# Second cross-attention: leading sums of odd pairs ahead of the turn of the next maximum, their remainder sums behind the spread

### What does this kernel compute?

```python
scale = DIM_HEAD ** (-0.5)
xn = layer_norm(x, g_x, b_x)
ln = layer_norm(latents, g_l, b_l)
q = jnp.einsum('bnd,de->bne', ln, Wq)
kv_in = jnp.concatenate([xn, ln], axis=1)
kv = jnp.einsum('bnd,de->bne', kv_in, Wkv)
k, v = jnp.split(kv, 2, axis=-1)
...
q = q * scale
sim = jnp.einsum('bhid,bhjd->bhij', q, k)
...
attn = jax.nn.softmax(sim, axis=-1)
out = jnp.einsum('bhij,bhjd->bhid', attn, v)
out = out.transpose(0, 2, 1, 3).reshape(b, m, INNER)
out = jnp.einsum('bne,ed->bnd', out, Wout)
return layer_norm(out, g_o, b_o)
```

### What does the change do?

On TensorE, the 18 leading products of each odd pair (except the last pair) go ahead of the turn of the next maxima; the 9 remainder products stay behind the spread and now precede the scores in one piece. The six clock-keeping products of the first round (three calls, each of which the trace shows as two products) are gone, and the wait for the keys' copy out of the shared bank is for all units. On ScalarE the odd pair's normalisation goes ahead of the rounding of the next odd pair. On VectorE the odd pair's reciprocal goes from between the two maxima to behind the masks.

```diff
@@ cross1_vector
             masked_group(j, 0)
             masked_group(j, 1)
+            weigh_invert(v, k, w, 2 * j - 3)
         top_of(j, 0)
-        if j >= 2:
-            weigh_invert(v, k, w, 2 * j - 3)
         top_of(j, 1)
@@ cross1_scalar
         if j < CHUNKS:
             first_masked(j)
+        if j >= 2:
+            weigh_normalise(a, k, w, ended + 1)
         weigh_lead(a, w, cross1_pair(c, second), second)
         if j >= 2:
-            weigh_normalise(a, k, w, ended + 1)
             copy_sums(ended, 2)
@@ cross1_tensor
-        split = SECOND_CHUNK_AFTER if j == 2 else LAST_SCORES_AFTER
         if j >= 2:
-            weigh_sums(pe, k, w, ended + 1, range(0, split))
+            weigh_sums_of_rest(pe, k, w, ended + 1)
         if j < CHUNKS:
             scores(j, range(1, GROUPS9))
-        if j >= 2:
-            weigh_sums(pe, k, w, ended + 1, range(split, K9))
         weigh_sums_of_lead(pe, k, w, first)
         if j < CHUNKS - 1:
             scores(j + 1, range(1))
         weigh_sums_of_rest(pe, k, w, first)
         if j == 1:
-            pe.wait_ge(k.p1.taken, KEY_UNITS - 1)
-            keep_clock(pe, k, k.psC, 3)
+            pe.wait_ge(k.p1.taken, KEY_UNITS)
         if j < CHUNKS:
+            weigh_sums_of_lead(pe, k, w, first + 1)
             turn_top(j)
```

More of the change, by code:

```diff
@@ L1130 @@
 SCORE_BANKS = 2
-LAST_SCORES_AFTER, SECOND_CHUNK_AFTER = 4, 7
 VALUES_AFTER, TURN_AFTER = 3, 6
```

### Where does the old version spend its time?

One profiled execution on the slowest core, in us unless ns is written; L12 is line 12 of the kernel. 1 busy time (PEld: TensorE's weight loads), 2 busy tenths in 40 slices (PEclk: granted clock), 3 DMA queues, 4 the chain that ended last, 5 costly groups with the idle time before them and its releaser, 6 DMA issues.

```text
span 262.1 us, 6317 instructions; the slowest of 8 cores (259.1 to 262.1 us)
## 1 busy us (share of the span) xinstructions
PE 238.9 (91%) x2671; PEld 182.0 (69%) x2671; DVE 159.3 (61%) x314; ACT 123.1 (47%) x205; POOL 67.2 (26%) x56
## 2 busy tenths in 40 slices
PE   0499989999998999899999998979989999999994
PEld 0495868988997654565664686969779877765552
DVE  0897899978772139775113568888886045364232
ACT  1163533546696578546141425644747342472210
POOL 1005727758433210000085000708270000000000
PEclk9999999999999999999999999999999999999999
DMA  5994789996606499422808940000089999970000
GB/s 78 320 327 159 178 238 273 266 258 216 203 3 220 168 274 348 174 54 110 316 6 244 315 198 3 3 3 3 1 250 307 322 361 328 350 295 0 3 0 10
DMA packets 9772, 47.05 MB, mean 180 GB/s; under 512 B 1552, under 2 KB 1936, under 8 KB 6800
## 3 DMA queue, kind: packets, MB, share of 16 engines
q1 hardware_dynamic: 9744, 46.65, 56.6%
HBM read 42.39 MB, written 0.07 MB: 162 GB/s over the span
## 4 chain that ended last, share of the span: by engine, by line
PE 64%; DVE 19%; ACT 7%; issue 6%; DMA 2%; DVEq 0%; ACTq 0%
PE psA L1107 5%; PE psE L92 3%; PE psE L1678 3%; PE psF L74 3%; ACT workspace L260 3%; DVE workspace L1215 3%; PE psF L75 2%; PE psF L76 2%; DMA raw<-in_ctx 2%; PE psE L83 2%; PE psB L74 2%; PE psA L74 2%; PE psB L107 2%; PE psE L114 2%; PE psA L75 2%
## 5 line engine op out<-in xcount | busy, mean ns | idle before, releaser
L273 POOL TENSOR_TENSOR pl<-workspace,ph 128x1152 fp32r<-128x1152 f32 x6 | 16.0, 2680 | 37.0 <-ACT ph L267 37.0
L74 PE MATMUL psF<-ctx_hi,ph 128*128 128x258 f32 x68 | 20.5, 301 | 0.9 <-DVE pl L273 0.9
L75 PE MATMUL psF<-ctx_lo,ph 128*128 128x258 f32 x68 | 19.2, 283 | 0.0
L76 PE MATMUL psF<-ctx_hi,pl 128*128 128x258 f32 x68 | 19.2, 283 | 0.0
L260 ACT ACTIVATE turned<-turned 128x1024 f32<-128x1024 f32 x8 | 8.5, 1061 | 13.4 <-DVE turned L511 13.4
L1215 DVE TENSOR_REDUCE workspace<-workspace 128x128 f32<-128x1152 f32 x6 | 13.3, 2229 | 1.7 <-ACT workspace L1276 1.3
L74 PEld LDWEIGHTS psF<-ctx_hi,ph 128*128 128x128 f32 x68 | 12.8, 189 | 1.5 <-DVE pl L273 1.1
L1039 POOL TENSOR_TENSOR slot_b<-slot_b,workspace 128x2048 f32<-128x2048 f32 x1 | 4.6, 4561 | 36.0 <-DMA slot_b<-in_f_w 36.0
L500 DVE TENSOR_TENSOR workspace<-psA,workspace 128x1024 f32<-128x1024 f32 x10 | 11.9, 1219 | 3.0 <-PE psA L76 3.0
L75 PEld LDWEIGHTS psF<-ctx_lo,ph 128*128 128x128 f32 x68 | 12.9, 190 | 0.0
L76 PEld LDWEIGHTS psF<-ctx_hi,pl 128*128 128x128 f32 x68 | 12.9, 189 | 0.0
(11 more groups left out here) (464 smaller groups left out, 676.9 us busy)
## 6 DMA issues: line engine op xcount, KB each, us to landing
workspace<-workspace SPq DMA_DIRECT2D x32, 128.0 KB, 2.9
turned_e<-in_e SPq DMA_DIRECT2D x3, 768.0 KB, 9.0
probs_e<-in_e SPq DMA_DIRECT2D x3, 768.0 KB, 16.3
rows_e<-in_e SPq DMA_DIRECT2D x3, 768.0 KB, 21.6
slot_b<-in_f_w SPq DMA_DIRECT2D x2, 1024.0 KB, 7.5
probs_h<-in_f_h SPq DMA_DIRECT2D x2, 1024.0 KB, 8.6
rows_h<-in_f_h SPq DMA_DIRECT2D x2, 1024.0 KB, 14.6
weights_e<-in_e SPq DMA_DIRECT2D x2, 768.0 KB, 13.0
```

Of the source, the lines that this page charges most:

```text
L74: pe.matmul(out, lh, rh, start=start, stop=False)
L75: pe.matmul(out, lh, rl, start=False, stop=False)
L76: return pe.matmul(out, ll, rh, start=False, stop=stop)
L273: engine.tensor_tensor(w.pl[e % 2][:, 0:w.tiles, :], pr, w.ph[e % 2][:, 0:w.tiles, :].bitcast(F32), ALU.subtract).then_inc(w.rested, 1)
```

### What were the times without the change?

| | |
|---|---|
| time, median of 3 runs | 264.15 us (263.92 to 264.52) |
| the profiled execution's own time | 263.9 us |
| its span on the slowest core | 262.1 us |
| TensorE matmuls busy | 238.9 us (91%) |
| VectorE busy | 159.3 us (61%) |
| ScalarE busy | 123.1 us (47%) |
| GpSimd busy | 67.2 us (26%) |
| TensorE busy from 172 to 182 us | 9.24 us |
| TensorE busy from 202 to 212 us | 10.00 us |

### What was expected?

TensorE and VectorE were taken to bound the kernel together. A lag of 0.4 us in the first round, grown to 1.4 us by the second turn and carried on, was summed to +1.2 us: 265.4 us, range 264.3 to 266.4.

### Faster or slower?

Change in run time: +1.3%.

| | before | after |
|---|---|---|
| time, median | 264.52 us (263.92 to 265.79, 5 runs) | 267.98 us (267.29 to 269.64, 5 runs) |
| ratio after to before, 95% interval | | 1.0129 (1.01 to 1.0157) |
| the profiled execution's own time | 263.9 us | 267.29 us |
| its span on the slowest core | 262.1 us | 265.5 us |

A forecast was written before the change was run, and what follows sets the result against it.

The forecast's parts named there:

- The first round, 0.4 us late: First round: the moved products start where the clock-keeping ones did, about 169.75, and the turn comes about 0.4 us late.
- The second round, 1.0 us more: Up to the second turn, 2.2 us of products come in and 0.7 us vanish: about 1.4 us late, near 184.3.
- The third round, no more lag: In the third round both orders need about the same time, so the lag of 1.4 us stays.
- the sum: The forecast's total over all rounds and the last stretch: +1.2 us, for 265.4 us.
- Standing still was priced as lost time only: Behind the second spread TensorE stands about 1.5 us before mask-dependent scores; in the last round it awaits the next pair.
- The way to the other side: In middle rounds VectorE's tops end last, no 1.4 us lag, 0.83 us plus idle time gained: 263.2 us; faster 0.10.

### Why was the prediction wrong?

The direction was right, the time was not: 265.4 us with a range of 264.3 to 266.4 was forecast, and 267.98 us was measured, 3.4 us over the kernel before instead of 1.2.

The main cause of the measured outcome has two parts. The first is the order of the work: the 18 leading products of each odd pair stand ahead of the turn of the next maxima, and the slot behind the spread, from which they came, is left empty while TensorE waits 1.67 us for VectorE's first mask, where it waited 0.24 us before. That is 1.45 us on every core. It was shown on cores with a full clock (52.9 us for 51.4, from VectorE's first subtraction of the maxima to its sum of the two output halves), and again with throwaway products in the waits, on 16 of 16 cores. It takes both, the emptied slot and the next pair's products ahead of the turn: with only the first odd pair moved the wait was the same 1.67 us, and the second round took 11.18 us on a full clock, for 11.28 before.

The second is TensorE's clock: behind the two new stretches of standing still (1.67 and 1.69 us) it fell to 0.50, 1.2 GHz, on about half of the cores each time (7 and 8 of 16), at 1.5 and 1.3 us a fall. The slowest of eight cores sets the time. In the profiled execution it had both falls, and in all five executions of the first comparison its mean clock was 0.981 to 0.994, where one fall alone makes 0.994 (a lower clock in earlier stages can add to it).

With ten throwaway products in each stretch no core of 16 fell, and the kernel stood at 1.0058 of the kernel before, and without them, on the same chip, at 1.0115. The intervals of these two ratios touch (1.003 to 1.0085 and 1.0082 to 1.0147), and the medians differ by 0.6 us only, so that the falls' part of the whole time is less certain than their part of the stage. The Trainium skill, TensorE: Matmul & The Clock Gate, "HAM oscillation — how this bites in real kernels", tells of a kernel in which waits for DMA of about 3 to 5 us between bursts of products brought the lower clock back at every burst. The traces here agree that a wait can bring it, and differ in the size: 1.67 us was enough, though only on 7 of 16 cores.

Point by point:

- **The first round, 0.4 us late: right.** The products were to take the place of the clock-keeping ones and to end behind VectorE's maximum. Measured 0.34 us. With the first odd pair alone moved, this was the whole cost, 0.3 us on a full clock.
- **The second round, 1.0 us more: right.** The prediction took the lag from 0.4 to 1.4 us there. Measured 1.07 us on a full clock. With the first round left alone and only the later pairs moved, it was 1.8 us: then 18 products came in ahead of the second turn, and none had gone from behind the spread before it.
- **The third round, no more lag: right**, 0.04 us. Behind it the sum takes 1.2 us from a lag of 1.4 without saying where the 0.2 us are won back, and they were not: from the last round's spread maxima to the output sum it was 18.11 for 18.10 us. So the sum was 0.25 us short for the order of work.
- **Standing still was priced as lost time only: this step failed.** The prediction foresaw "about 1.5 us of standing still" and TensorE waiting for the next pair, and charged nothing for what the engine's clock does behind such a stretch. The order of the work accounts for 1.45 of the 3.4 us, so some 1.9 us are left for this, an estimate by difference; on a second chip the throwaway products took 1.5 us off by the ratios and 0.6 us by the medians. The hint lay in the code: the six products that the change removes are there to keep the clock. With these alone taken out of the kernel before, and no work moved, TensorE stood still for 1.59 us ahead of the turn, and on four of eight cores the clock fell to 0.50 and the second round took 12.0 to 12.4 us for 11.3.
- **The way to the other side, a gain of about 1 us to 263.2 us: did not come.** It needed VectorE's maxima to end last in the middle rounds. In the second round VectorE waited 1.64 us for the turn on a full clock and 3.20 us behind a fall, for 0.53 us before. With the first odd pair alone moved its condition did hold (TensorE waited 0.76 us for the maximum), and then only 0.1 of the first round's 0.36 us was won back.

What stays open is which cores fall in an execution, as the same core of the same kernel fell in one and not in another, and how much of the 3.4 us of the whole time the falls make.

### What carries over to other kernels?

Products moved ahead of a point of the chain that all wait for must fit into idle time that is there; look also at the slot they leave, as work taken out from ahead of a wait for another engine shortens nothing. Price a new wait of TensorE twice, as time and as a possible fall of its clock on some core, and remember that the slowest of eight cores sets the time: a fall that half of the cores have is likely to be paid by one of them. Read the clock by stage and by core, not as the mean of the span: here the mean of the slowest core was 0.983 while the clock was half for some three microseconds, twice.

### What did the hardware show that was not expected?

A stretch of standing still of 1.67 us was followed by a clock of 0.50 from 178 us to past 181 us. It isn't certain: 7 of 16 cores fell behind that stretch and 9 did not, with the same instructions. Behind the second stretch, of 1.69 to 1.71 us, 8 of 16 fell, but only 1 of 8 in the kernel in which the later odd pairs alone were moved and the clock-keeping products stayed. With the clock-keeping products alone taken out, standing still for about 1.6 us gave 4 of 8, and the 0.9 us in the kernel before gave none of 8.

The same fall costs differently by what ends last: 1.5 us in the changed kernel's second round, 0.7 to 1.1 us in the kernel before without its clock-keeping products, and 0.5 us with only the first odd pair moved, where TensorE had 0.76 us to spare.

There was a second kind of lower clock, on another pattern. In the kernel before without its clock-keeping products, the windows of core 0 in the last stretch, two microseconds each, show 0.81, with TensorE never idle:

```profile
204.00:206.00 2.00, 2.00 (x19) 2.00 (x17) 1.68 (x2) 0.81 (x2) 0.00 (x0) 0.93 1.00 341
206.00:208.00 2.00, 2.00 (x19) 1.86 (x19) 0.17 (x1) 1.02 (x3) 0.00 (x0) 0.81 1.02 315
208.00:210.00 2.00, 2.00 (x27) 1.92 (x26) 0.00 (x0) 0.28 (x1) 0.00 (x0) 0.81 0.99 295
```

All of cores 0 to 3 had it there, 18.9 to 19.1 us for 18.1 us in the last stretch, and none of cores 4 to 7. The Trainium skill, TensorE: Matmul & The Clock Gate, "Seeing it yourself", tells of a limit that takes a whole die to 13/16 of the clock, 0.81, once three of its cores run dense products. The trace agrees in the number and in the cores; what brought it on was not tested here. So 0.50 on single cores behind an idle stretch and 0.81 on a whole die with TensorE busy are two things. In the stretches compared here the changed kernel showed only the first.
